# Third block of gathered rows transposed with all 128 rows, and a new order of the stages on every engine

## The chip, the cores and the metric

The kernel runs on one core of a Trainium2 chip. The metric is the device time of one execution in microseconds. Before the change the median of three runs is 314.1 us (313.82 to 314.38).

## What is computed

A macaron block on 2048 tokens of 128 features: a half-weighted mixture-of-experts layer, an attention over channels, and the same mixture-of-experts layer once more. The reference, cut to what matters:

```python
x = x + 0.5 * ffn(layernorm(x))
x = x + attn(layernorm(x))
x = x + 0.5 * ffn(layernorm(x))

def ffn(x):                      # E = 8 experts, top 2, capacity 320
    xn = xf * rsqrt(mean(xf * xf) + eps)
    topk_p, topk_i = top_k(softmax(xn @ router_w.T), 2)
    order = argsort(~sel, axis=1, stable=True)
    dispatch = order[:, :capacity]
    xg = xf[dispatch]
    eout = (silu(xg @ rg) * (xg @ ru)) @ rd
    routed = zeros.at[dispatch].add(eout * w * valid)
    shared = (silu(x @ sg) * (x @ su)) @ sd
    return shared + routed

def attn(x):                     # q, k, v from x; the softmax runs over channels
    z = softmax(einsum('byq,byk->bkq', q, k) / sqrt(d))
    return merge_heads(einsum('byz,bvy->bvz', z, v)) @ Wo.T
```

## The kernel before

The 2048 tokens are 16 tiles of 128, in 4 chunks of 4 tiles (512 tokens). Each of the two mixture layers is a list of units: the shared network of a chunk (8 hidden tiles of 128), or an expert (4 hidden tiles over its 320 gathered tokens). Layer 0 runs shared chunks 0 and 1, the 8 experts, shared chunks 2 and 3; layer 1 runs chunks 0, 1, the first four tiles of chunk 2, the 8 experts, the rest of chunk 2, chunk 3. One hidden tile of one unit is a slot; there are 128 of them, 16 shared, 32 expert, 16 shared in layer 0, then the same number in layer 1.

In slot n TensorE does the gate and up passes (`gate_up`, lines 446 to 476: six matmuls, since each operand is split into a high and a low part), ScalarE the silu (line 713), VectorE the product `hidden` (line 828), and TensorE, two slots later, `down` (lines 496 to 525; line 516 for shared units, 523 for experts, where one call shows as two matmuls). `gate_up(n)` waits for the hidden product of slot n-2.

Everything else is placed between the slots by hand. `TENSOR_STAGES`, `SCALAR_STAGES`, `VECTOR_STAGES` and `POOL_STAGES` (lines 23 to 90) list (half-slot, step, argument). Half-slot 2n is behind `gate_up(n)` on TensorE; half-slot 2n+1 is behind the silu, the hidden product or the `down` of that slot. Each engine runs its own list strictly in order, so a step that waits holds all behind it on that engine. POOL (GpSimd) has a plain order without slots. The steps:

- `ln`, `ln_var`: statistics of a chunk on VectorE (lines 839 to 849); `ffn_pow` on POOL: 1/sqrt; `apply`: the normalised chunk XN, on ScalarE (line 686), for chunk 0 on VectorE (line 885). `start` on VectorE prepares the router's weights and waits for the constants.
- `transpose` (lines 527 to 541, 719, 889): XN turned through PSUM into xT_hi and xT_lo. `route` (line 554): the router's logits. `rms`, `ffn_rms`: the router's scale.
- `best`, `choose`: top 2 and the mask; `rank` (lines 568 to 573 on TensorE, 941 on VectorE), `place` (949 to 963): each token's slot in its expert; `slot_map` (583, 970 to 978): the table of rows per expert. `gate` (lines 729 to 741): the gates, and a DMA of the chunk's rows to DRAM.
- `split(p)`: piece p of the 20 weight pieces. ScalarE rounds it to wgu_hi (line 717), and either POOL (line 1161, about 1.3 us) or VectorE (line 834, about 0.7 us) subtracts for wgu_lo; the pieces named in `POOL_STAGES` are POOL's. Pieces 0 to 3 are the shared network's, then two for each expert. They reach SBUF through a ring of 4, each when the low part four pieces back is done.
- `gather(l, e)` on POOL: three indirect DMAs (line 1173) fetch 128, 128 and 64 rows into xg, a ring of 6. `gathered`: three transposes on TensorE (lines 587 to 593), the high and low parts on ScalarE (746) and VectorE (987), slots and weights of the rows (990 to 994). It runs 1.5 slots ahead of its expert. `out_copy` and `out_turn` (line 599) bring the expert's output back, VectorE scales it (1017) into yw, a ring of 3, and `add_outputs` on POOL scatters it with three indirect DMAs (line 1187). xg is set to zero once at the start (line 1128).
- `combine`, `finish`: the scattered sums are read back and added.
- `a_...`: the attention of a chunk: `a_stats`, `a_var`, `attn_pow`, `a_apply`, `a_turn` (606), `a_gram` (617), `a_gq` (627), `a_kq` (634, 1043, 1046), `a_own`, `a_exp`, `a_norm`, `a_pv` (642), `a_mix` (650), `a_out` (657, 1080).
- `warm(count)` (line 494): matmuls of ones whose result nobody reads.

PSUM banks psM0 and psM1 are shared by all these steps; `take` waits until the last reader is done. `BLOCKS` is (0, 128), (128, 128), (256, 64): the row ranges of an expert's 320 rows.

## Time and profile before

| what | value |
|---|---|
| median of the runs | 314.1 us (313.82 to 314.38, 3 runs) |
| the profiled execution | 311.8 us, its span 310.0 us |
| TensorE (PE) busy | 294.3 us, 95% |
| VectorE (DVE) busy | 209.4 us, 68% |
| ScalarE (ACT) busy | 125.3 us, 40% |
| GpSimd (POOL) busy | 133.7 us, 43% |
| granted TensorE clock | 1.000 |

The span runs from the first to the last instruction. PE is TensorE's matmuls, PEld its weight loads, which overlap them. A row of a timeline gives the start in us, the duration, engine, line, operation, tiles and count; what stands in brackets is the idle time of the engine ahead of it and what ended it. Matmuls are pipelined: from start to start is what one costs, its own duration is longer.

### The profile page before, as it was taken

What the parts mean: (1) busy time and instruction counts of PE and PEld (TensorE: products, weight loads), DVE (VectorE), ACT (ScalarE), POOL (GpSimd) and SP (SyncE); (2) the same over time, 40 slices, a digit from 0 to 9 for tenths busy, and PEclk for the clock granted to TensorE, in tenths of its full rate; (3) what the DMA queues carried; (4) which work ended last, traced back from release to release, by engine and by line L of the source; (5) the groups of instructions that cost most, each with busy time, mean ns of one, the idle gap of its engine ahead of it and who ended that gap; (6) DMA issues with size and microseconds to landing.
All of it is one profiled execution on the core that took longest, in us unless ns stands there. A gap on an engine that the chain in (4) does not pass through costs nothing.

```text
span 310.0 us, 5573 instructions
## 1 busy us (share of the span) xinstructions
PE 294.3 (95%) x1877; PEld 253.2 (82%) x1877; DVE 209.4 (68%) x749; ACT 125.3 (40%) x284; POOL 133.7 (43%) x153
## 2 busy tenths in 40 slices
PE   2878999999999999999989999999999999999996
PEld 0567888788888888889877889888898888888886
DVE  4999999576565543675779889966445555553474
ACT  2645453444433332255553563343233343333221
POOL 7666132884777763030114120210775577745000
PEclk9999999999999999999999999999999999999999
DMA  7479843493111110620001000111121012100462
GB/s 216 183 233 346 270 132 81 110 313 119 49 44 43 45 38 28 201 71 3 0 0 34 3 2 0 38 36 37 39 43 37 34 45 44 42 32 30 143 185 86
DMA packets 25935, 26.62 MB, mean 86 GB/s; under 512 B 2866, under 2 KB 19380, under 8 KB 25780
## 3 DMA queue, kind: packets, MB, share of 16 engines
q1 hardware_dynamic: 18052, 18.49, 18.7%
q0 software_dynamic: 3072, 5.31, 6.3%
q10 hardware_dynamic: 4784, 2.48, 2.8%
q8 instruction: 15, 0.25, 0.3%
q14 instruction: 12, 0.10, 0.1%
HBM read 16.25 MB, written 10.01 MB: 85 GB/s over the span
## 4 chain that ended last, share of the span: by engine, by line
PE 83%; DVE 12%; DMA 2%; issue 1%; POOL 1%; ACT 1%; DVEq 0%
PE psD L516 15%; PE psD L523 11%; PE psG L441 8%; PE psU L441 7%; PE psU L443 7%; PE psG L442 7%; PE psU L442 7%; PE psG L443 7%; PE psM L592 2%; PE psM L554 2%; PE psM L599 2%; DVE stat L839 1%; PE psM L617 1%; DMA X<-x 1%; PE psM L516 1%; DMA xg<-rows,slot_row 1%
## 5 line engine op out<-in xcount | busy, mean ns | idle before, releaser
L713 ACT ACTIVATE S<-psG 128x512 f32<-128x512 f32 (+1 forms) x127 | 65.6, 517 | 130.1 <-PE psU L443 129.6
L828 DVE TENSOR_TENSOR Hd<-S,psU 128x512 f32<-128x512 f32 (+1 forms) x127 | 73.9, 582 | 57.6 <-ACT S L713 53.3
L516 PE MATMUL psD<-wd,Hd 128*128 128x128 f32 x480 | 64.7, 276 | 0.0
L516 PEld LDWEIGHTS psD<-wd,Hd 128*128 128x128 f32 x480 | 61.7, 191 | 3.6
L1173 POOL DMA_INDIRECT xg<-rows,slot_row x48 | 45.9, 956 | 36.3 <-DMA rows<-XN 14.1
L1187 POOL DMA_INDIRECT sums<-yw,home x48 | 46.0, 958 | 30.7 <-DVE yw L1017 18.9
L523 PE MATMUL psD<-Hd,wd 128*128 128x320 f32 x128 | 44.6, 432 | 0.0
L1134 POOL TENSOR_TENSOR rstd<-var_eps,mhalf 128x4 f32<-128x4 f32 x11 | 11.5, 1045 | 60.8 <-DVE var_eps L849 60.8
L441 PE MATMUL psG<-xgT_hi,wgu_hi 128*128 128x320 f32 x64 | 32.3, 505 | 0.3 <-DVE Hd L828 0.2
L441 PE MATMUL psG<-xT_hi,wgu_hi 128*128 128x512 f32 (+1 forms) x67 | 32.2, 480 | 0.0
L442 PE MATMUL psU<-xT_lo,wgu_hi 128*128 128x512 f32 (+1 forms) x67 | 25.8, 385 | 0.0
L441 PE MATMUL psU<-xT_hi,wgu_hi 128*128 128x512 f32 (+1 forms) x67 | 25.8, 385 | 0.0
L443 PE MATMUL psU<-xT_hi,wgu_lo 128*128 128x512 f32 (+1 forms) x67 | 25.8, 384 | 0.0
L442 PE MATMUL psG<-xT_lo,wgu_hi 128*128 128x512 f32 (+1 forms) x67 | 25.8, 384 | 0.0
L443 PE MATMUL psG<-xT_hi,wgu_lo 128*128 128x512 f32 (+1 forms) x67 | 25.7, 384 | 0.0
L1017 DVE TENSOR_SCALAR yw<-psM,wsl 128x128 f32<-128x128 f32 (+1 forms) x48 | 13.7, 342 | 13.2 <-PE psM L599 13.2
L523 PEld LDWEIGHTS psD<-Hd,wd 128*128 128x128 f32 x128 | 21.2, 189 | 0.5
L686 ACT ACTIVATE XN<-X,shift,rstd 128x128 f32<-128x128 f32 x44 | 18.1, 484 | 5.2 <-POOL shift L1135 5.2
L441 PE MATMUL psU<-xgT_hi,wgu_hi 128*128 128x320 f32 x64 | 19.9, 311 | 0.0
L443 PE MATMUL psU<-xgT_hi,wgu_lo 128*128 128x320 f32 x64 | 19.8, 310 | 0.0
L442 PE MATMUL psG<-xgT_lo,wgu_hi 128*128 128x320 f32 x64 | 19.8, 309 | 0.0
L443 PE MATMUL psG<-xgT_hi,wgu_lo 128*128 128x320 f32 x64 | 19.7, 308 | 0.0
(158 smaller groups left out, 525.6 us busy)
## 6 DMA issues: line engine op xcount, KB each, us to landing
raw<-w_gate_up SPq DMA_DIRECT2D x20, 256.0 KB, 4.0
sums<-zeros SPq DMA_DIRECT2D x16, 256.0 KB, 6.5
sums<-sums SPq DMA_DIRECT2D x16, 256.0 KB, 3.2
rows<-XN ACTq DMA_DIRECT2D x8, 262.0 KB, 3.6
...
xg<-rows,slot_row POOLq DMA_INDIRECT x48, 2.6
sums<-yw,home POOLq DMA_INDIRECT x48, 2.2
```

The source lines that it names most:

```text
L441: pe.matmul(ps[:, c0:c1], wgu_hi[:, o:o + P], hi, start=True, stop=False)
L442: pe.matmul(ps[:, c0:c1], wgu_hi[:, o:o + P], lo, start=False, stop=False)
L443: mm = pe.matmul(ps[:, c0:c1], wgu_lo[:, o:o + P], hi, start=False, stop=True)
L516: mm = pe.matmul((psM[0] if late else psD[u % 2])[:, tokens], Hd[:, n % H_RING, tokens], wd[:, ht * P:(ht + 1) * P], start=(k == 0 and t i ...
L523: mm = pe.matmul(psD[u % 2][:, 0:N], wd[:, ht * P:(ht + 1) * P], Hd[:, n % H_RING, 0:N], start=(k == 0), stop=(k == tiles - 1))
L686: ins = act.activation(XN[:, t, 0:H], X[:, t, :], ACT.Identity, bias=shift[:, k, t:t + 1], scale=rstd[:, k, t:t + 1])
L713: act.activation(S[:, n % 2, 0:N], psG[n % 2][:, 0:N], ACT.Silu).then_inc(silu_done, 1)
L828: dve.tensor_tensor(Hd[:, n % H_RING, 0:N], S[:, n % 2, 0:N], psU[n % 2][:, 0:N], ALU.mult)\
L1017: ins = dve.tensor_scalar(yw[0:n, g % YW_RING, j, :], psM[1][0:n, j * P:(j + 1) * P], wsl[0:n, g % XG_RING, j:j + 1], None, ALU.mult)
L1134: then(pool.tensor_tensor(rstd[:, k, ts], var_eps[:, k, ts], mhalf[:], ALU.pow))
L1173: pool.indirect_dma_start(out=xg[0:n, g % XG_RING, j, :], out_offset=None, in_=rows_dram[l], in_offset=bass.IndirectOffsetOnAxis(ap=slot_r ...
L1187: pool.indirect_dma_start(out=sums_dram[l], out_offset=bass.IndirectOffsetOnAxis(ap=home[0:n, g % XG_RING, j:j + 1], axis=0), in_=yw[0:n, ...
```

## The change

Two things. First, in `gathered` on TensorE the third transpose takes all 128 rows of the third block instead of its 64, and writes 128 columns of PSUM instead of 64; lines 746 and 987 still read 320 columns. Rows 64 to 127 of that block hold the zeros of the start. The loads and the other transposes are as before.

Second, the four lists are replaced. No step but `warm` is added or dropped. The `warm` calls of 3 and 10 at the start and of 3 and 5 at half-slots 126 and 127 go, one of 6 at 127 comes. POOL's pieces were 0 to 6, 8, 9, 13, 16, and are now 0 to 4, 6, 7, 10, 11, 18, 19; VectorE has the other nine. The lists' old and new entries that the text speaks of:

```diff
 TENSOR_STAGES
-    (-57, "warm", 3), (-57, "transpose", 0), (-15, "warm", 10), (-13, "transpose", 1), (-5, "route", 0),
-    (1, "rank", 0), (2, "transpose", 2), (3, "route", 1), (8, "rank", 1), (9, "slot_map", 0), (11, "transpose", 3),
+    (-52, "transpose", 0), (-13, "route", 0), (-11, "transpose", 1), (1, "rank", 0), (3, "route", 1),
+    (3, "transpose", 2), (8, "rank", 1), (9, "slot_map", 0), (10, "route", 2), (13, "transpose", 3), (13, "rank", 2),
...
-    (25, "slot_map", 3), (115, "a_turn", 0), (115, "a_gram", 0), (116, "a_gq", 0), (119, "a_gram", 1),
-    (121, "a_turn", 1), (121, "a_kq", 0), (124, "a_gq", 1), (125, "a_kq", 1), (125, "a_pv", 0), (126, "a_mix", 0),
-    (126, "a_turn", 2), (126, "warm", 3), (126, "a_out", 0), (126, "a_gram", 2), (126, "a_pv", 1), (126, "a_gq", 2),
-    (126, "a_mix", 1), (126, "a_kq", 2), (126, "a_out", 1), (127, "transpose", 4), (127, "warm", 5),
-    (127, "route", 4), (130, "rank", 4), (131, "a_pv", 2), (133, "a_mix", 2), (133, "transpose", 5),
-    (134, "route", 5), (134, "a_out", 2), (135, "a_gram", 3), (135, "a_turn", 3), (135, "rank", 5), (136, "a_gq", 3),
+    (14, "slot_map", 1), (15, "route", 3), (20, "rank", 3), (21, "slot_map", 2), (24, "slot_map", 3),
+    (115, "a_turn", 0), (115, "a_gram", 0), (117, "a_gq", 0), (118, "a_kq", 0), (119, "a_gram", 1),
+    (119, "a_turn", 1), (120, "a_gq", 1), (121, "a_kq", 1), (124, "a_pv", 0), (125, "a_turn", 2), (125, "a_mix", 0),
+    (126, "a_out", 0), (126, "a_gram", 2), (126, "a_pv", 1), (126, "a_gq", 2), (126, "a_mix", 1), (127, "a_out", 1),
+    (127, "a_kq", 2), (127, "transpose", 4), (127, "warm", 6), (128, "route", 4), (129, "a_pv", 2), (130, "rank", 4),
+    (131, "transpose", 5), (133, "a_mix", 2), (134, "a_out", 2), (135, "route", 5), (136, "a_gram", 3),
...
-    (152, "route", 7), (154, "rank", 7), (155, "slot_map", 6), (158, "slot_map", 7),
+    (149, "slot_map", 5), (150, "transpose", 7), (152, "route", 7), (155, "rank", 7), (156, "slot_map", 6),
+    (159, "slot_map", 7),
 SCALAR_STAGES
...
-    (144, "a_mix", 3), (146, "gate", 5), (147, "apply", 7), (151, "transpose", 7), (152, "gate", 6), (157, "gate", 7),
+    (143, "a_mix", 3), (147, "gate", 6), (150, "apply", 7), (151, "transpose", 7), (156, "gate", 7),
 VECTOR_STAGES
-    (-27, "ln", 0), (-23, "ln_var", 0), (-17, "apply", 0), (-11, "ln", 1), (-11, "ln_var", 1), (-11, "transpose", 0),
-    (-8, "ln", 2), (-8, "rms", 0), (-7, "ln_var", 2), (-7, "rms", 1), (-6, "start", 0), (-5, "ln", 3), (-4, "rms", 2),
-    (-3, "ln_var", 3), (-3, "best", 0), (-3, "choose", 0), (-3, "transpose", 1), (-2, "rank", 0), (3, "transpose", 2),
+    (-103, "start", 0), (-27, "ln", 0), (-25, "ln_var", 0), (-21, "ln", 1), (-19, "ln_var", 1), (-16, "apply", 0),
+    (-11, "ln", 2), (-11, "transpose", 0), (-11, "ln_var", 2), (-11, "ln", 3), (-10, "rms", 0), (-5, "rms", 1),
+    (-5, "rms", 2), (-4, "ln_var", 3), (-3, "best", 0), (-3, "choose", 0), (-2, "transpose", 1), (0, "rank", 0),
+    (1, "place", 0), (4, "best", 1), (5, "choose", 1), (5, "split", 5), (6, "transpose", 2), (7, "rank", 1),
...
-    (107, "combine", 0), (109, "a_stats", 0), (109, "a_var", 0), (110, "combine", 1), (112, "a_stats", 1),
-    (114, "a_var", 1), (115, "combine", 2), (117, "combine", 3), (119, "a_stats", 2), (121, "a_kq", 0),
-    (122, "a_var", 2), (122, "a_own", 0), (124, "a_exp", 0), (124, "a_norm", 0), (124, "a_kq", 1), (124, "a_own", 1),
+    (107, "combine", 0), (108, "a_stats", 0), (109, "a_var", 0), (111, "combine", 1), (112, "a_stats", 1),
+    (112, "a_var", 1), (114, "combine", 2), (115, "a_stats", 2), (116, "a_kq", 0), (117, "a_own", 0),
+    (118, "a_var", 2), (121, "a_exp", 0), (121, "a_norm", 0), (122, "combine", 3), (123, "a_kq", 1),
+    (123, "a_own", 1), (124, "a_exp", 1), (125, "a_norm", 1), (125, "a_out", 0), (125, "ln", 4), (125, "ln_var", 4),
...
-    (156, "place", 7), (158, "slot_map", 7), (245, "finish", 0), (247, "finish", 1), (249, "finish", 2),
-    (254, "finish", 3),
+    (156, "place", 7), (157, "slot_map", 7), (243, "finish", 0), (246, "finish", 1), (249, "finish", 2),
+    (253, "finish", 3),
 POOL_STAGES
-    ("ffn_pow", 0), ("split", 0), ("ffn_pow", 1), ("ffn_pow", 2), ("split", 1), ("ffn_rms", 0), ("split", 2),
-    ("split", 3), ("ffn_rms", 1), ("split", 4), ("ffn_pow", 3), ("split", 5), ("ffn_rms", 2), ("split", 6),
-    ("ffn_rms", 3), ("split", 8), ("split", 9), ("gather", 0, 0), ("gather", 0, 1), ("split", 13), ("gather", 0, 2),
-    ("split", 16), ("gather", 0, 3), ("add_outputs", 0, 0), ("gather", 0, 4), ("add_outputs", 0, 1), ("gather", 0, 5),
+    ("ffn_pow", 0), ("ffn_pow", 1), ("split", 0), ("ffn_pow", 2), ("ffn_rms", 0), ("split", 1), ("ffn_rms", 1),
+    ("split", 2), ("split", 3), ("ffn_pow", 3), ("ffn_rms", 2), ("split", 4), ("split", 6), ("split", 7),
+    ("ffn_rms", 3), ("split", 10), ("split", 11), ("gather", 0, 0), ("gather", 0, 1), ("gather", 0, 2),
+    ("gather", 0, 3), ("gather", 0, 4), ("add_outputs", 0, 0), ("split", 18), ("split", 19), ("gather", 0, 5),
+    ("gather", 0, 6), ("add_outputs", 0, 1), ("add_outputs", 0, 2), ("gather", 0, 7), ("add_outputs", 0, 3),
...
-    ("gather", 1, 3), ("gather", 1, 4), ("add_outputs", 1, 0), ("add_outputs", 1, 1), ("gather", 1, 5),
-    ("add_outputs", 1, 2), ("gather", 1, 6), ("gather", 1, 7), ("add_outputs", 1, 3), ("add_outputs", 1, 4),
+    ("gather", 1, 2), ("gather", 1, 3), ("add_outputs", 1, 0), ("gather", 1, 4), ("add_outputs", 1, 1),
+    ("gather", 1, 5), ("gather", 1, 6), ("add_outputs", 1, 2), ("gather", 1, 7), ("add_outputs", 1, 3),

 gathered, TensorE
-                for j, (r0, n) in enumerate(BLOCKS):
-                    mm = pe.transpose(ps[:, r0:r0 + n], xg[0:n, g % XG_RING, j, 0:H], ident[0:n, 0:n])
+                for j in range(NB):
+                    mm = pe.transpose(ps[:, j * P:(j + 1) * P], xg[:, g % XG_RING, j, 0:H], ident)
```

## Rows read from the trace of the kernel before

**Rows 1.** The page's first part: busy us, share of the span, instructions.

```profile
PE 294.3 (95%) x1877; PEld 253.2 (82%) x1877; DVE 209.4 (68%) x749; ACT 125.3 (40%) x284; POOL 133.7 (43%) x153
```

**Rows 2.** The page's fourth part: the chain that ended last, by engine.

```profile
PE 83%; DVE 12%; DMA 2%; issue 1%; POOL 1%; ACT 1%; DVEq 0%
```

**Rows 3.** Timeline of TensorE, 65 to 80 us, in the experts of layer 0.

```profile
65.07 0.70 PE L523 MATMUL psD<-Hd,wd 128*128 128x320 f32 x2
...
65.92 0.14 PEld L592 LDWEIGHTS psM<-cst,xg 64*128 64x128 f32 x1 [0.17 <-issue]
...
66.38 0.31 PE L442 MATMUL psG<-xgT_lo,wgu_hi 128*128 128x320 f32 x1
...
67.11 0.70 PE L523 MATMUL psD<-Hd,wd 128*128 128x320 f32 x2
...
67.80 0.31 PE L442 MATMUL psG<-xgT_lo,wgu_hi 128*128 128x320 f32 x1
...
71.37 0.49 PE L599 MATMUL psM<-cst,oT 128*128 128x128 f32 x3
...
71.69 0.70 PE L523 MATMUL psD<-Hd,wd 128*128 128x320 f32 x2
```

**Rows 4.** Timeline of all engines, 0 to 22 us.

```profile
4.28 0.49 DVE L855 BATCH_NORM_STATS2 stat<-X 128x6 f32<-128x128 f32 x2 [2.76 <-DMA X<-x]
...
8.48 0.86 DVE L839 BATCH_NORM_STATS2 stat<-X 128x6 f32<-128x128 f32 x4
...
9.10 3.57 PE L494 MATMUL psD<-ones 128*128 128x512 bf16 x10
...
13.70 1.27 POOL L1161 TENSOR_TENSOR wgu_lo<-raw,wgu_hi 128x512 fp32r<-128x512 f32 x1
...
13.91 1.09 DVE L872 TENSOR_SCALAR msq<-mv 128x4 f32<-128x4 f32 x1
...
14.50 0.36 PE L441 MATMUL psG<-xT_hi,wgu_hi 128*128 128x256 f32 x1
...
18.94 0.19 PE L568 MATMUL psM<-mask,tri 128*128 128x32 bf16 x1 [2.07 <-DVE mask L930]
```

**Rows 5.** Timeline of TensorE, 21 to 62 us.

```profile
28.25 0.19 PE L568 MATMUL psM<-mask,tri 128*128 128x32 bf16 x1 [0.91 <-DVE mask L930]
...
58.26 0.61 PE L592 MATMUL psM<-cst,xg 128*128 128x128 f32 x3 [0.59 <-DMA xg<-rows,slot_row]
...
60.07 0.38 PE L441 MATMUL psG<-xgT_hi,wgu_hi 128*128 128x320 f32 x1
```

**Rows 6.** Timeline of POOL: first gathers of both layers, first scatter of layer 1.

```profile
52.30 1.17 POOL L1173 DMA_INDIRECT xg<-rows,slot_row  x1 [8.47 <-DVE slot_row L976]
...
217.21 1.04 POOL L1173 DMA_INDIRECT xg<-rows,slot_row  x1 [14.09 <-DMA rows<-XN]
...
237.65 1.01 POOL L1187 DMA_INDIRECT sums<-yw,home  x1 [2.03 <-DVE yw L1017]
```

**Rows 7.** Timeline of TensorE, 134 to 184 us: attention and the hand-over.

```profile
150.13 0.61 PE L627 MATMUL psM<-wa,gram 128*128 128x128 f32 x4
...
158.59 0.71 PE L627 MATMUL psM<-wa,gram 128*128 128x128 f32 x4 [0.46 <-ACT pv L766]
...
163.16 1.24 PE L494 MATMUL psD<-ones 128*128 128x512 bf16 x5
164.82 0.28 PE L554 MATMUL psM<-wr_parts,xT_hi 128*128 128x16 f32 x1 [0.42 <-DVE xT_lo L900]
...
165.74 0.48 PE L441 MATMUL psG<-xT_hi,wgu_hi 128*128 128x512 f32 x1
...
176.22 0.28 PE L554 MATMUL psM<-wr_parts,xT_hi 128*128 128x16 f32 x1 [0.43 <-DVE xT_lo L900]
```

**Rows 8.** The page's fifth part, POOL's gathers: busy, mean ns of one, idle before.

```profile
L1173 POOL DMA_INDIRECT xg<-rows,slot_row x48 | 45.9, 956 | 36.3 <-DMA rows<-XN 14.1
```

**Rows 9.** Timeline of TensorE, 213 to 300 us: the transposes of expert 5, layer 1.

```profile
256.75 0.58 PE L592 MATMUL psM<-cst,xg 128*128 128x128 f32 x3
```

More of the change, by code:

```diff
@@ L36 @@
+    (136, "a_turn", 3), (137, "a_gq", 3), (137, "rank", 5), (138, "a_kq", 3), (139, "transpose", 6),
+    (139, "slot_map", 4), (141, "route", 6), (142, "a_pv", 3), (143, "a_mix", 3), (144, "a_out", 3), (145, "rank", 6),
+    (149, "slot_map", 5), (150, "transpose", 7), (152, "route", 7), (155, "rank", 7), (156, "slot_map", 6),
+    (159, "slot_map", 7),
 )
 SCALAR_STAGES = (
-    (-86, "split", 0), (-74, "transpose", 0), (-36, "apply", 1), (-26, "split", 1), (-8, "split", 2),
-    (-3, "transpose", 1), (-2, "split", 3), (-1, "apply", 2), (4, "transpose", 2), (4, "split", 4), (8, "split", 5),
@@ L50 @@
-    (144, "a_mix", 3), (146, "gate", 5), (147, "apply", 7), (151, "transpose", 7), (152, "gate", 6), (157, "gate", 7),
+    (-132, "split", 0), (-124, "transpose", 0), (-33, "split", 1), (-22, "apply", 1), (-15, "split", 2),
+    (-13, "transpose", 1), (-11, "split", 3), (-7, "apply", 2), (1, "split", 4), (4, "split", 5), (6, "transpose", 2),
+    (7, "split", 6), (8, "gate", 0), (9, "gate", 1), (11, "split", 7), (12, "apply", 3), (13, "transpose", 3),
+    (15, "split", 8), (17, "split", 9), (19, "split", 10), (20, "gate", 2), (21, "gate", 3), (24, "split", 11),
@@ L54 @@
-    (-8, "ln", 2), (-8, "rms", 0), (-7, "ln_var", 2), (-7, "rms", 1), (-6, "start", 0), (-5, "ln", 3), (-4, "rms", 2),
-    (-3, "ln_var", 3), (-3, "best", 0), (-3, "choose", 0), (-3, "transpose", 1), (-2, "rank", 0), (3, "transpose", 2),
-    (3, "best", 1), (5, "place", 0), (5, "choose", 1), (7, "rank", 1), (7, "slot_map", 0), (9, "place", 1),
-    (9, "split", 7), (11, "best", 2), (11, "choose", 2), (13, "rms", 3), (13, "rank", 2), (13, "transpose", 3),
-    (14, "slot_map", 1), (16, "place", 2), (17, "best", 3), (17, "choose", 3), (20, "rank", 3), (20, "split", 10),
@@ L69 @@
-    (137, "a_kq", 3), (137, "slot_map", 4), (137, "a_own", 3), (139, "a_exp", 3), (139, "transpose", 6),
-    (139, "a_norm", 3), (140, "place", 5), (140, "best", 6), (141, "choose", 6), (144, "rank", 6), (144, "a_out", 3),
-    (144, "ln", 7), (145, "ln_var", 7), (145, "slot_map", 5), (146, "place", 6), (148, "rms", 7),
-    (150, "transpose", 7), (151, "best", 7), (152, "choose", 7), (154, "rank", 7), (155, "slot_map", 6),
-    (156, "place", 7), (158, "slot_map", 7), (245, "finish", 0), (247, "finish", 1), (249, "finish", 2),
@@ new lines @@
+    (132, "a_out", 2), (133, "ln", 6), (134, "ln_var", 6), (134, "best", 5), (135, "choose", 5), (136, "rms", 6),
+    (137, "rank", 5), (137, "a_kq", 3), (138, "a_own", 3), (138, "slot_map", 4), (139, "transpose", 6),
+    (139, "a_exp", 3), (139, "a_norm", 3), (140, "best", 6), (141, "place", 5), (144, "choose", 6), (145, "a_out", 3),
+    (145, "rank", 6), (146, "ln", 7), (146, "ln_var", 7), (147, "rms", 7), (147, "slot_map", 5), (149, "place", 6),
+    (150, "transpose", 7), (152, "best", 7), (153, "choose", 7), (153, "rank", 7), (155, "slot_map", 6),
```

44 lines of the change are left out of this document (19 added, 25 removed).

## Prediction

> **What bounds the kernel now.** I read the page's busy part first: TensorE works 95% of the span, the next engine 68% [rows 1]. The chain that ended last says the same by place: 83% of it is TensorE, 12% VectorE, 2% DMA [rows 2]. So a microsecond of TensorE work saved inside the long loops is a microsecond of the span, and what others do counts only where TensorE waits for them. The timeline of TensorE then gives the few places where it does wait: 2.07 us for the first mask at 18.94 [rows 4]; 0.91 us for the second mask at 28.25 and 0.59 us for the first gathered rows at 58.26 [rows 5]; in the hand-over between the layers 0.46 us twice (158.59, and again 1.6 us later) and 0.42 us (164.82), and 0.43 us at 176.22 [rows 7]. The reader is to see there that before 60 us the chain runs through VectorE and the first gather, and that from 62 to 150 and from 222 us on nothing but TensorE's own work stands in the way.
>
> **Part 1, the third transpose (line 592).** With the block's 64 rows, the weight load of the third transpose does not run ahead as the others do: it starts at 65.92 after 0.17 us in which its queue stood [rows 3]. The whole price comes out by comparing two stretches of the same two-step `down` and the gate pass behind it. With the transposes between: 65.07 to 66.38, 1.31 us. Without: 67.11 to 67.80, 0.69 us. So three transposes cost 0.62 us. The turn of the expert's output (line 599) is three transposes whose weights all have 128 rows: 71.37 to 71.69, 0.32 us [rows 3]. A third block with 128 rows should be like these: 0.30 us less, 16 times. The first of the 16 lies on the gather's chain and is counted there; 15 x 0.30 = 4.5 us. Bounds: 0.62 us is the most that could go and 0.32 the least it could become, so not above 16 x 0.30 = 4.8; if the row count was not the reason, nothing goes, and the 64 more columns would cost up to half of one 0.107 us transpose each, 16 x 0.05 = 0.9 us lost. I take 4.5, because the stood queue belongs to the 64-row load alone. Rows 64 to 127 of the third block are zeros from the memset at the start, and line 746 reads 320 columns as before, so nothing else is added.
>
> **Part 2, start to first expert.** Moved: `start` goes ahead of `ln` 0, `ln` and `ln_var` 1 ahead of `apply` 0; the 3 and 10 warm matmuls are gone; `route` 0 goes ahead of `transpose` 1; ffn_pow 1 ahead of split 0 on POOL. Costs: `ln` 0 began at 4.28 [rows 4]; five small operations ahead of it are some 0.5 us, and it waits for the constants too, so about 5.1. `ln` 1 must have its rows; the trace shows only that they were there by 8.48 [rows 4], which bounds a wait there by 0 and about 1.5 us. Gains: shared operations stop behind POOL's splits. Example: the split of 13.70 lasts 1.27 us, and the msq operation of 13.91 lasts 1.09 for four elements a partition [rows 4]. Such holds on the chain to 28 us (XN, msq, gap, choice, gap, blk_row) sum to some 4 us. In the new order POOL does pow and rms work where VectorE normalises, and `ln_var` 3 ends about 1.2 us earlier than before; the first mask then comes 0.7 to 1.9 us earlier, by whether a split falls beside gap and mask. Pieces 5, 8, 9 instead of 7, 10 on VectorE ahead of slot_map 3 cost one more split, some 0.7 us. slot_map 3 no longer stands behind a `down` of 0.9 us on TensorE, and POOL's splits 10 and 11 end before the table is there.
>
> From the first gather to the first expert pass the chain is fixed: 52.30 to 60.07, 7.8 us [rows 5, 6]. It starts when VectorE has the slot table, so what VectorE gains is what the expert gains. I take 1.8 us plus the 0.2 us of its cheaper transposes = 2.0. Bounds: all the waits up to there gone, 2.07 + 0.91 + 0.59 plus the 0.3 behind it, 3.9 us; below, one us lost, if `ln` 1 waits its 1.5 us and the holds move instead of going. After 60 us POOL's split 13 no longer meets the small operations of `gathered` 0, worth 0.3 us of a 0.39 us gap at 61.8; bound 0 to 0.4.
>
> The ten warm matmuls of 9.10 took 3.57 us, 0.36 each, where five of 163.16 took 1.24 [rows 4, 7]: part of them ran at the lower of the two levels, 1.2 GHz, although the granted clock reads full all along. Without them the first gate passes, which run from 14.50 to the wait that ends at 18.94, thus to 16.87 [rows 4], may run at that level and take up to 2.1 us longer. Their cover is the 2.07 us wait that follows. With the mask 1.2 us earlier only 0.9 of cover is left, so up to 1.2 us can come back; this is in the lower bound.
>
> **Part 3, hand-over between the layers.** The attention stages of chunks 0 and 1 sit some half-slots to 5 half-slots earlier, `route` 4 goes behind the first gate pass, and 3 + 5 warm matmuls become 6. Before, from the end of gate pass 62 (150.13) to gate pass 64 (165.74) there are 15.6 us [rows 7]. In it: gq 1 and kq 1 (0.9 us, now earlier), `route` 4 (0.92 us: 164.82 to 165.74), three warms (0.7, at the rate of the five), waits 0.6 + 0.6 (pitch beyond the normal, idle 0.46 each), five warms and the wait behind (1.6). The new order by the durations of these rows: pv 0, down, turn 2, mix 0 (2.2 us), gate pass 63 (1.45), out 0 (0.9), and from there the longer of two strands. VectorE adds the chunk, statistics 0.86 + 0.6, POOL 1.3, ScalarE 1.65, transposes 0.45, copies 0.6 + 0.6: gate pass 64 some 11.6 us behind pass 62. Adding the 0.9 and 0.92 that only moved, 13.4 against 15.6: 2.2 gained; I take 2.0. The six warms (1.3 us) fit into the wait for those two copies. Bounds: 3.5 if both strands close up, below nothing (one us lost) if VectorE, which now waits for kq 0 ahead of the hidden product of slot 58, holds the passes behind it. The cover there is thin: 2.2 us of TensorE work against 2.0 us of VectorE's.
>
> The waits of 176.22, 180 and 222 (0.59, 0.28, 0.24 beyond the normal pitch) are loosened: `route` 5 goes behind a `down`, gate 7 ahead of a silu, so that the last rows reach DRAM 1.7 us sooner, while slot_map 7 goes behind a `down`. Of 1.1 us I take 0.5, bounds 0 and 1.1. The end (finish 0 to 3) moves one or two half-slots on VectorE, which is idle there over 1 us a slot: nothing.
>
> **Sum.** 4.5 + 2.0 + 0.3 + 2.0 + 0.5 = 9.3 us. The profiled execution took 311.8 us; 302.5 follows. The median of the runs, 314.1, lies 2.3 above it, so 304.8.
>
> **Rivals.**
> *No row effect.* Only the order counts: 4.8 us gained, 0.9 lost to columns: 310.2. Against it stand the stood load and the 0.32 us of line 599.
> *The order gives nothing*, each wait being replaced by the next, since VectorE stays the chain to 28 us and has one split more: only the 4.5: 309.6.
> *Everything closes up:* 4.8 + 3.9 + 0.4 + 3.0 + 1.0 = 13.1: 301.0.
> *Slower, POOL becomes the bound of the experts.* An indirect DMA holds POOL 0.96 us and 0.30 pass to the next [rows 8], so three gathers and three scatters are 7.5 us per expert against TensorE's 6.63, soon 6.33. What hides it is POOL's lead. In layer 1 the new list puts gather 4 behind scatter 0 and gather 5 behind scatter 1. From 217.21 four gathers end at 232.3, scatter 0 waits for 237.65 less 0.5 [rows 6], then 3.8 us each: gather 5 lands at about 253.8; its transposes stood at 256.75 [rows 9], now 255.3. 1.5 us are left. From the point where a gather lands later than that, each expert costs 1.2 us more; five experts in each of two layers are 12 us, and 311.8 - 9.3 + 12 + 2.3 = 316.8. For it: the small lead. Against: the sum above shows it positive everywhere, and in layer 0 gather 7 even comes 5 us earlier.
>
> The Trainium skill, page "SBUF — State Buffer", section "Who interferes with whom", holds that a VectorE operation with two SBUF inputs blocks fully against a GpSimd one that reads SBUF. The 1.09 us of msq is such a hold, though it has one input. It would make every split left among small operations cost up to 1.3 us, which is why I stay at the middle of the first term.
>
> **Chances.** Forecast 60%, own range 302.5 to 307.5; order gives nothing 17%; no row effect 10%; everything closes up 9%; slower 4%. To hold 8 in 10 the range takes most of the two cases above and half of the one below: 302.0 to 309.8. This kernel's measurement can tell about 0.2% from no change. Faster by more than that 93%, within it 3%, slower 4%.
>
> **What would show it.** In the new trace the third transpose starts 0.11 us behind the second, without a stood load, and the stretch from `down` to the second gate pass is 1.0 instead of 1.31. The first mask stands near 17.5 instead of 18.94, the first gather near 50.5, the first expert pass near 58. Gate pass 64 follows pass 62 by less than 14 us. It is wrong if the expert period stays 6.63, if POOL never waits in the experts, or if the first mask comes later than before.

## The result and the profile after

The kernel after takes 304.38 us (median of 4 executions, 304.28 to 304.51), the kernel before, on the same chip, 313.96 (311.01 to 314.38). The ratio is 0.9733, 95% interval 0.9695 to 0.9771. The forecast was 304.8, range 302.0 to 309.8. The profiled executions lie closer together than the medians: 311.82 us before, 304.28 after, so 7.5 us and not 9.6. Both numbers need an explanation.

| | before | after |
|---|---|---|
| median of the runs | 313.96 us | 304.38 us |
| profiled execution, span | 311.82, 310.0 us | 304.28, 302.5 us |
| spread of the executions | 3.4 us | 0.2 us |

Page of the kernel after, its first part and the engines of its chain, beside [rows 1, 2]:

```profile
PE 286.4 (95%) x1862; PEld 252.2 (83%) x1862; DVE 205.8 (68%) x749; ACT 125.6 (42%) x284; POOL 132.9 (44%) x153
...
PE 85%; DVE 9%; DMA 2%; issue 1%; POOL 1%; ACT 0%; ACTq 0%; DVEq 0%
```

TensorE has lost 7.9 us of busy time, but part of that is warm matmuls which stood in waits. The chain has moved from VectorE (12% to 9%) to TensorE.

Timeline of TensorE in the experts of layer 0 after, beside [rows 3]:

```profile
63.54 0.70 PE L523 MATMUL psD<-Hd,wd 128*128 128x320 f32 x2
64.08 0.49 PE L592 MATMUL psM<-cst,xg 128*128 128x128 f32 x3
64.33 0.39 PE L441 MATMUL psG<-xgT_hi,wgu_hi 128*128 128x320 f32 x1
64.56 0.31 PE L442 MATMUL psG<-xgT_lo,wgu_hi 128*128 128x320 f32 x1
...
69.57 0.49 PE L599 MATMUL psM<-cst,oT 128*128 128x128 f32 x3
69.90 0.70 PE L523 MATMUL psD<-Hd,wd 128*128 128x320 f32 x2
```

From `down` to the gate pass's second matmul it is now 1.02 us (63.54 to 64.56) instead of 1.31, and the three transposes of gathered rows last 0.49 us, as those of line 599 do.

Timeline of all engines at the start after, beside [rows 4]:

```profile
4.74 0.23 DVE L1087 CAST tri<-cst 128x128 bf16<-128x128 f32 x1 [3.22 <-DMA wr<-w_router]
...
5.24 0.48 DVE L855 BATCH_NORM_STATS2 stat<-X 128x6 f32<-128x128 f32 x2
...
7.05 0.86 DVE L839 BATCH_NORM_STATS2 stat<-X 128x6 f32<-128x128 f32 x4
...
12.48 0.15 DVE L872 TENSOR_SCALAR msq<-mv 128x4 f32<-128x4 f32 x1
...
13.84 0.56 PE L441 MATMUL psG<-xT_hi,wgu_hi 128*128 128x256 f32 x1
...
14.42 0.41 PE L443 MATMUL psG<-xT_hi,wgu_lo 128*128 128x256 f32 x1
...
16.33 2.52 POOL L1161 TENSOR_TENSOR wgu_lo<-raw,wgu_hi 128x512 fp32r<-128x512 f32 x2
16.42 1.24 DVE L930 TENSOR_TENSOR mask<-choice 128x32 bf16<-128x32 f32 x1
...
17.27 0.28 PE L443 MATMUL psU<-xT_hi,wgu_lo 128*128 128x256 f32 x1
17.72 0.19 PE L568 MATMUL psM<-mask,tri 128*128 128x32 bf16 x1 [0.17 <-DVE mask L930]
...
21.04 1.69 POOL L1161 TENSOR_TENSOR wgu_lo<-raw,wgu_hi 128x512 fp32r<-128x512 f32 x1
21.53 1.42 DVE L961 TENSOR_TENSOR blk_row<-blk_hot,row_no 128x192 f16<-128x192 f16 x1
...
23.60 0.50 PE L441 MATMUL psG<-xT_hi,wgu_hi 128*128 128x512 f32 x1 [0.98 <-DVE Hd L828]
```

The first mask is at 17.72 (18.94 before), and TensorE waits only 0.17 us for it. Two things ate the rest. The mask operation, 0.19 us when nothing disturbs it, took 1.24 beside POOL's splits, which started just ahead of it; and a new wait of 0.98 us has appeared at 23.60, where gate pass 3 needs a hidden product that stands on VectorE behind `place` 0, whose last operation took 1.42 us beside POOL's split 4. The passes from 13.84 on, 0.41 us long each (14.42), run at the lower level of TensorE's clock, 1.2 GHz; at 17.27 the same matmul takes 0.28.

Timeline of POOL (first gather) and TensorE (transposes and first expert passes) after, beside [rows 5, 6]:

```profile
51.68 1.16 POOL L1173 DMA_INDIRECT xg<-rows,slot_row  x1 [1.43 <-DVE slot_row L976]
```

```profile
57.31 0.52 PE L592 MATMUL psM<-cst,xg 128*128 128x128 f32 x3 [0.41 <-DMA xg<-rows,slot_row]
...
59.03 0.39 PE L441 MATMUL psG<-xgT_hi,wgu_hi 128*128 128x320 f32 x1 [0.31 <-DVE xgT_lo L987]
...
60.80 0.39 PE L441 MATMUL psG<-xgT_hi,wgu_hi 128*128 128x320 f32 x1
```

Timeline of TensorE in the hand-over after, beside [rows 7]:

```profile
146.13 0.48 PE L441 MATMUL psG<-xT_hi,wgu_hi 128*128 128x512 f32 x1
...
154.25 0.71 PE L627 MATMUL psM<-wa,gram 128*128 128x128 f32 x4 [0.46 <-ACT pv L766]
...
157.98 0.66 PE L540 MATMUL psM<-cst,XN 128*128 128x128 f32 x4 [0.35 <-DVE X L1080]
158.47 1.46 PE L494 MATMUL psD<-ones 128*128 128x512 bf16 x6
160.19 0.47 PE L441 MATMUL psG<-xT_hi,wgu_hi 128*128 128x512 f32 x1 [0.26 <-DVE xT_lo L900]
```

From the start of gate pass 62 (146.13) to that of gate pass 64 it is 14.1 us; before it was 17.1. Of the 3.0 us, 1.8 are work that only moved across: gq 1 and kq 1 now stand ahead of pass 62, `route` 4 behind pass 64. The wait for pv (0.46) is still there.

Where the 7.5 us lie, read as the start of the same gate pass in both traces, before less after:

| gate pass | before | after | gained so far | since the row above |
|---|---|---|---|---|
| first of the experts, layer 0 | 60.08 | 59.03 | 1.05 | 1.05 |
| the second | 62.31 | 60.80 | 1.51 | 0.46 |
| behind the last expert of layer 0 | 113.20 | 109.81 | 3.39 | 1.88 (7 transposes, 0.27 each) |
| slot 80, four slots ahead of layer 1's experts | 215.12 | 210.03 | 5.09 | 1.70 |
| first of the experts, layer 1 | 225.17 | 219.52 | 5.64 | 0.55 |
| behind the last expert of layer 1 | 277.81 | 270.28 | 7.53 | 1.89 (7 transposes) |

### The profile page after: what moved, and what is told of

It is laid out like the page before. It is cut to its first block, busy times and chain, and to the rows that moved or that the text cites. A ratio compares the mean times of both kernels' runs of the same rounds, so it can differ in the third digit from the quotient of the medians.

```text
span 302.5 us, 5544 instructions
## 1 busy us (share of the span) xinstructions
PE 286.4 (95%) x1862; PEld 252.2 (83%) x1862; DVE 205.8 (68%) x749; ACT 125.6 (42%) x284; POOL 132.9 (44%) x153
## 4 chain that ended last, share of the span: by engine, by line
PE 85%; DVE 9%; DMA 2%; issue 1%; POOL 1%; ACT 0%; ACTq 0%; DVEq 0%
PE psD L516 16%; PE psD L523 11%; PE psG L441 8%; PE psU L441 7%; PE psU L443 7%; PE psG L442 7%; PE psU L442 7%; PE psG L443 7%; PE psM L592 2%; PE psM L599 2%; PE psM L554 1%; PE psM L617 1%; PE psM L657 1%; DVE stat L839 1%; DMA wr<-w_router 1%
## 5 line engine op out<-in xcount | busy, mean ns | idle before, releaser
L441 PE MATMUL psG<-xgT_hi,wgu_hi 128*128 128x320 f32 x64 | 29.8, 465 | 0.3 <-DVE xgT_lo L987 0.3
L1161 POOL TENSOR_TENSOR wgu_lo<-raw,wgu_hi 128x512 fp32r<-128x512 f32 x11 | 15.1, 1381 | 18.1 <-ACT wgu_hi L717 18.1
L442 PE MATMUL psU<-xgT_lo,wgu_hi 128*128 128x320 f32 x64 | 19.8, 309 | 0.0
```

Source lines behind the costliest of these rows:

```text
L441: pe.matmul(ps[:, c0:c1], wgu_hi[:, o:o + P], hi, start=True, stop=False)
L442: pe.matmul(ps[:, c0:c1], wgu_hi[:, o:o + P], lo, start=False, stop=False)
L1161: pool.tensor_tensor(wgu_lo[:, cols], raw[:, p % RAW_RING, :], wgu_hi[:, cols].bitcast(F32), ALU.subtract)\
```

## The experiments

Medians are compared with the kernel before measured beside them on the same chip: 312.8 us for the first four (13 executions), 312.98 for the next four (17), 312.25 for the last four (11). The chips differ: before was at 313.96 beside the first result.

### The transposes alone, and the order alone

**e1_rows_alone**, an edit of before:

```diff
-                for j, (r0, n) in enumerate(BLOCKS):
-                    mm = pe.transpose(ps[:, r0:r0 + n], xg[0:n, g % XG_RING, j, 0:H], ident[0:n, 0:n])
+                for j in range(NB):
+                    mm = pe.transpose(ps[:, j * P:(j + 1) * P], xg[:, g % XG_RING, j, 0:H], ident)
```

> The kernel before with the 128-row third transpose alone; its lists are untouched. Theory A (each of the 16 groups gives 0.27 us, as the steps between gate passes show, and TensorE is the only bound in the experts): span 310.0 - 4.3 = 305.7. Theory B (the old order of POOL takes part of it back): gather 7 of layer 0 was issued at 99.99 to 102.55 and lands near 105.1, just ahead of its transposes at 105.4; with seven groups 0.27 us shorter TensorE is there at 103.4 and waits some 1.7 us: span about 307.4, with a wait for the gathered rows ahead of the eighth transposes.

Measured: 310.71 us (309.11 to 312.22, 10 executions), ratio 0.9927, interval 0.9892 to 0.9961. **e2_order_alone** is the kernel after with the same lines turned back:

> The changed kernel with the 64-row third transpose back; the new lists stay. If the row count is the reason for the steps of 0.27 us per expert: span 302.5 + 4.3 = 306.8, expert period 6.63 again. If the new order caused them: 302.5. With e1 it gives the sum of the two parts: 7.5 if they add up, less in e1 + e2 where the one needs the other.

Measured: 308.57 us (308.35 to 309.20), ratio 0.9845, interval 0.9792 to 0.9897. Put into the new order, the rows are thus worth 308.57 - 304.38 = 4.2 us (the second number is from another chip), 16 times 0.26; put into the old order, only 2.1. Part of that gap is the clock: e1 has two executions at a mean granted clock of 0.984, where before has none. Among those at 0.989 before has a median of 313.8 (8 executions) and e1 of 310.7 (6), which is 3.1. TensorE's timeline of e1 shows one place where the gain is lost:

```profile
104.60 0.70 PE L523 MATMUL psD<-Hd,wd 128*128 128x320 f32 x2
105.89 0.52 PE L592 MATMUL psM<-cst,xg 128*128 128x128 f32 x3 [0.59 <-DMA xg<-rows,slot_row]
```

The next gate pass comes 0.8 us late (3.02 us behind the one ahead of it, where the other experts have 2.24), since the rows of expert 7 are: POOL goes from indirect DMA to indirect DMA there with 0.30 us between, and in the old list its gather 7 stands behind the scatters of expert 3. In the new list it stands ahead of them, and nothing waits. That is the mechanism of my fourth rival, and it was there, with the old order. Theory B had it at the right place and too large, 1.7 us for the 0.59 of the row. Some 0.3 us of the difference between 4.2 and 3.1 stay open.

### What the 64-row operand costs

**e3_third_twice**, the kernel after with the last block turned by two 64-row transposes, each writing its own 64 columns:

```diff
-                for j in range(NB):
+                for j in range(NB - 1):
                     mm = pe.transpose(ps[:, j * P:(j + 1) * P], xg[:, g % XG_RING, j, 0:H], ident)
+                for k in range(2):
+                    mm = pe.transpose(ps[:, 256 + 64 * k:320 + 64 * k], xg[0:64, g % XG_RING, 2, 0:H], ident[0:64, 0:64])
```

> The changed kernel with the third block's 64 rows turned twice, one behind the other, in two columns ranges: two 64-row operations side by side. If what costs is the passage from 128 rows to 64 and back, paid once per group: as e2 plus 16 x 0.06 to 0.1 for one more operation, span 307.8 to 308.4. If every 64-row operation costs its 0.27 us by itself: 302.5 + 2 x 4.3 = 311.1, and a second stood weight load in each group.

Measured: 309.45 us (309.37 to 309.98), ratio 0.9881, interval 0.9827 to 0.9934. That is 0.9 us over e2, 0.055 for each of the 16 added transposes, which is half of one of 0.107: its 64 columns and nothing more. The timelines of TensorE and its weight loads, e2 first, then e3:

```profile
64.95 0.59 PE L592 MATMUL psM<-cst,xg 128*128 128x128 f32 x3
...
65.27 0.14 PEld L592 LDWEIGHTS psM<-cst,xg 64*128 64x128 f32 x1 [0.17 <-issue]
...
65.47 0.41 PE L441 MATMUL psG<-xgT_hi,wgu_hi 128*128 128x320 f32 x1
```

```profile
64.16 0.38 PE L592 MATMUL psM<-cst,xg 128*128 128x128 f32 x2
64.47 0.20 PEld L594 LDWEIGHTS psM<-cst,xg 64*128 64x128 f32 x2 [0.17 <-issue]
64.47 0.34 PE L594 MATMUL psM<-cst,xg 64*128 64x64 f32 x2
...
64.74 0.42 PE L441 MATMUL psG<-xgT_hi,wgu_hi 128*128 128x320 f32 x1
```

From the first transpose to the gate pass it is 0.52 us with one 64-row load, 0.58 with two, and 0.25 in the kernel after (64.08 to 64.33 there). The price of 0.27 us is paid once for going from 128 rows to 64 and back, not for each 64-row operation. This is what the Trainium skill's page "TensorEngine Tiling (Array Packing)", section "Key Properties", leads one to expect (a change of mode drains the engine). The rule of the Trainium skill's page "TensorE: Matmul & The Clock Gate", section "LDWEIGHTS (loading the stationary operand)", that a load's time goes by its columns, would by itself have made e2 and the kernel after as good as equal. It says nothing of a changeover: the 64-row load itself takes no longer than the others (0.14 us), and what costs is the 0.17 us ahead of it and the delay behind.

### The warm matmuls of the start, and the clock

**e4_warm_back**, an edit of after:

```diff
-    (-52, "transpose", 0), (-13, "route", 0), (-11, "transpose", 1), (1, "rank", 0), (3, "route", 1),
+    (-57, "warm", 3), (-52, "transpose", 0), (-15, "warm", 10), (-13, "route", 0), (-11, "transpose", 1), (1, "rank", 0), (3, "route", 1),
```

> The changed kernel with the warm matmuls of 3 and 10 at the start back, ahead of route 0. In it the passes of slot 0 take 13.85 to 17.4 us at the lower clock, and the mask comes at 17.72. If the mask is what TensorE waits for there: passes end near 16.0, and the span stays 302.5 to 302.7, unless the ten delay route 0 (3.6 us from 10.0 end at 13.6, ready at 11.4): then the mask comes up to 2.2 us later and the span is up to 2 us longer. If the lower clock is what sets the start: 1 us shorter.

Measured: 306.12 us (305.76 to 307.58), ratio 0.9765, interval 0.9713 to 0.9817. The time by stretches of e4 and then of the kernel after (columns: window; width; busy us and count of PE, PEld, DVE, ACT, POOL; granted clock; DMA share; GB/s):

```profile
14.00:21.00 7.00, 5.21 (x45) 4.85 (x43) 6.12 (x27) 4.35 (x10) 6.92 (x8) 0.94 0.44 108
21.00:28.00 7.00, 7.00 (x28) 6.27 (x28) 6.76 (x30) 1.46 (x3) 1.27 (x2) 0.57 0.96 324
28.00:35.00 7.00, 7.00 (x57) 6.15 (x56) 5.36 (x15) 3.90 (x12) 1.32 (x2) 1.00 1.05 395
```

```profile
14.00:21.00 7.00, 6.83 (x45) 6.33 (x45) 6.73 (x32) 4.87 (x10) 6.92 (x8) 1.00 0.42 104
21.00:28.00 7.00, 6.02 (x40) 4.96 (x39) 6.86 (x27) 3.00 (x8) 3.25 (x3) 1.00 0.98 332
28.00:35.00 7.00, 7.00 (x61) 6.43 (x60) 6.73 (x34) 4.02 (x12) 1.36 (x2) 1.00 1.08 369
```

In e4 the granted clock is 0.57 of full on the mean from 21 to 28 us: with the warm matmuls the clock was up early, TensorE then stood 1.77 us waiting for the mask, and behind that some 6.8 us ran at 1.2 GHz (the clock lost in the first two rows together). TensorE got through 28 matmuls there instead of 40. The mask itself came 1.5 us later than in the kernel after (19.20), because `route` 0 stands behind the ten.

Such a stretch is in nearly every execution of the kernels with warm matmuls at the start. The mean clock of an execution is below 0.996 in 55 of the 63 executions of before, e1, e4 and e10 beside the experiments, and in 1 of the 57 of the kernels without them. 37 of the 55 have 0.989 or less, which is the whole stretch; the other 18 have 0.994 or 0.995, about half of it. Of before, those at 0.999 or more took 311.06 to 311.97 us (5 executions), those at 0.989 from 312.67 to 314.35 (23, median 313.25). So the drop costs about 1.4 us over all chips. Within one chip it is 2.7, 1.7 and 1.8 us, but with only one, one and three executions at the full clock; in e4 it is 1.8 (307.5 to 305.76). The profiled execution of before (311.8, clock 1.0) is one without it. The drop thus accounts for 1.4 us or more of the 2.3 us between it and the median; the clocks of the three executions behind that median are not on record, so that it is the whole of it is not shown.

**e5_before_no_warm**: would before have gained by leaving them out?

```diff
-    (-57, "warm", 3), (-57, "transpose", 0), (-15, "warm", 10), (-13, "transpose", 1), (-5, "route", 0),
+    (-57, "transpose", 0), (-13, "transpose", 1), (-5, "route", 0),
```

> The kernel before with one edit: the two groups of warm-up matmuls at the start (3 and 10) are left out. Theory A: the early warm-ups raise the granted clock of TensorE before there is steady work, and in some executions it falls back to the lower level for a stretch, which is why the kernel before takes anything from 311.1 to 314.4 us. Without them the median is 310.5 to 311.5 us, executions lie within 1 us of each other, and the granted clock, once up, stays up. Theory B: the spread has nothing to do with them. Then the executions still lie 3 us apart and the median stays at 312.8 us, or rises by up to 1 us because the first gate passes run at the lower clock.

Measured: 312.41 us (311.54 to 314.29, 12 executions), ratio 0.9994, interval 0.9972 to 1.0016. Both theories are half wrong. The mean clock is 0.999 or 1.0 in all twelve, so the drop is tied to the warm matmuls; but the spread stays and nothing is gained. The trace shows what replaces it: the first gate passes run at 1.2 GHz, gate pass 1 starts 2.2 us later than in before, and 0.8 us of that is left at the end. In the old order the warm matmuls and what they bring about cancel.

**e9_after_again** is the kernel after, unchanged, on the chip of the last four.

> The kernel after, unchanged, to learn how far its executions lie apart and to stand beside the other three. Theory A: without warm-ups at the start the granted clock rises once and stays, and its executions lie within 1 us of each other, 304.2 to 305.2 us, with a granted clock of 1.0 in every one. Theory B: the narrow spread of 304.3 to 304.5 us was chance; executions lie 2 us or more apart, as those of the kernel before without its warm-ups did (311.5 to 314.3 us).

Measured: 304.86 us (304.70 to 305.51, 5 executions), ratio 0.9750, interval 0.9719 to 0.9781, clock 1.0 in every one: theory A, with one execution 0.3 us above its bound, and the two medians of the same kernel show how far chips differ. Its profiled execution (305.51) shows where executions of one kernel part. VectorE's timeline, where the kernel after had no wait at 7.05:

```profile
7.70 0.87 DVE L839 BATCH_NORM_STATS2 stat<-X 128x6 f32<-128x128 f32 x4 [0.68 <-DMA X<-x]
```

VectorE waits 0.68 us for the rows of chunk 1, and the first gate pass starts 0.66 us later (14.50, not 13.84). The profiled executions of e2, e7, e8 and e12 wait 0.38 to 0.78 us there, those of after and e6 not at all. With this wait and the clock, two sources of the spread are known. They do not explain all of it: e5 spreads over 2.8 us and e6 over 2.0 at full clock.

### The start and the hand-over, each turned back

**e10_start_back** is the kernel after with all four lists of layer 0 (below slot 100; POOL's up to its first attn_pow) from before; **e6_handover_back** is the kernel after with the rest of the four lists from before. Cut to the first lines that change in each:

```diff
 e10, TENSOR_STAGES
-    (-52, "transpose", 0), (-13, "route", 0), (-11, "transpose", 1), (1, "rank", 0), (3, "route", 1),
+    (-57, "warm", 3), (-57, "transpose", 0), (-15, "warm", 10), (-13, "transpose", 1), (-5, "route", 0),
...
 e6, TENSOR_STAGES
-    (115, "a_turn", 0), (115, "a_gram", 0), (117, "a_gq", 0), (118, "a_kq", 0), (119, "a_gram", 1),
+    (115, "a_turn", 0), (115, "a_gram", 0), (116, "a_gq", 0), (119, "a_gram", 1), (121, "a_turn", 1),
...
```

> The kernel after with everything of layer 0 ahead of slot 100, and POOL up to the attention's first power operation, in the order of the kernel before (its two groups of warm-ups among it); transposes with 128 rows and the hand-over as after. The gate passes' starts in the two traces give the start 1.5 us, so 305.9 us in an execution whose granted clock stays at 1.0. Theory A: most executions have the stretch at the lower clock that comes with the warm-ups, which costs 1.5 to 2 us more, so the median is 307.2 to 307.8 us. Theory B, my forecast's sum: the start is worth 2.3 us with no help from the clock: 306.7 us with executions within 1 us.

Measured: 308.24 us (306.72 to 308.91), ratio 0.9845, interval 0.9811 to 0.9880. Two executions kept the clock, 306.72 and 306.82; the four others, 308.15 to 308.91, did not. So the new start is worth 1.9 us with the clock undisturbed, and 3.4 us between the medians (308.24 - 304.86). Theory A was right on the mechanism and 0.4 us low; at full clock it had 305.9, 0.9 too low, for it left out what is lost at expert 7. The slices of TensorE's clock on its page:

```profile
PEclk9977999999999999999999999999999999999999
```

Its trace shows where the undisturbed part lies: 0.5 us ahead of the second expert pass, 0.9 us at expert 7, whose rows come late from POOL as in e1, and the start itself.

> The kernel after with the whole of layer 1 and the hand-over between the layers (slots 107 onwards, and POOL from the attention's first power operation on) in the order of the kernel before; start and transposes as after. My forecast gave 2.5 us to these slots together, so 306.9 us; the starts of the gate passes in the two traces give them 1.7 us between slots 64 and 115 and 0.5 us of it at the first gather of layer 1, so 306.1 to 306.6 us. Rival: the gain at the hand-over is only the start's gain passed on differently, and the time stays at 304.4 us.

Measured: 306.50 us (306.06 to 308.05), ratio 0.9812, interval 0.9784 to 0.9839. In its trace the gate passes before slot 60 stand within 0.1 us of the kernel after; from slot 84 on they are 1.80 us behind it, with 0.07 us ahead at the start: the hand-over and the rest of layer 1 are worth 1.9 us, as the expectation from the traces had it, and not the 2.5 of the forecast.

Together: 4.2 (e2) + 1.9 (e6) + 1.9 (e10) = 8.0 us, beside 7.5 in the traces, and 1.5 more for the clock: 9.5, beside 9.6 between the medians. These mix three chips, so agreement to 0.5 us is what they can show.

### Four attempts at the waits that are left

The expectations of these four call the silu with its hidden product the GELU.

**e7_table_early**, the reading of the fourth slot table ahead of a hidden product:

```diff
-    ..., (22, "split", 9), (25, "slot_map", 3), (25, "split", 12),
+    ..., (22, "split", 9), (24, "slot_map", 3), (25, "split", 12),
```

> The kernel after, with DVE's reading of the fourth slot table one slot earlier (24 instead of 25), ahead of its share of the GELU in that slot. Theory A: the first gathers wait for that reading, which DVE does 1.4 us after TensorE has given the table; they start 1.0 us earlier, the two waits of TensorE ahead of the first expert (0.56 and 0.47 us) go, and the time is 303.4 us. Theory B: with the gathers earlier, what is late next is the GELU held behind the reading or the eviction of the transposed rows, and no more than 0.3 us is left: 304.1 to 304.4 us.

Measured: 304.60 us (303.48 to 305.27), ratio 0.9725, interval 0.9700 to 0.9751: no gain. The table is read 1 us sooner, but the gather does not follow (POOL's timeline):

```profile
52.55 1.16 POOL L1173 DMA_INDIRECT xg<-rows,slot_row  x1 [1.54 <-issue]
```

It starts 3.7 us behind gate pass 12 (48.84), where the kernel after has 3.6. The gather also waits until the rows of block 3 are in DRAM; their store was issued at 46.57 and took 5.1 us. The wait for the table hid one for a transfer, which neither theory had named. That it is the store is read from the kernel's waits (line 1168), not shown by a run: the row names no releaser.

**e11_table_and_gate** moves that store too:

```diff
-    ..., (20, "gate", 2), (21, "gate", 3), (24, "split", 11),
+    ..., (20, "gate", 2), (20, "gate", 3), (24, "split", 11),
```

> The kernel after with DVE's reading of the fourth table at slot 24 instead of 25, and ScalarE's gate 3, which issues the store of block 3's rows, ahead of the GELU of slot 20. Moving the table alone left the first gather where it was: POOL then waited until 52.55 us for that store, issued at 46.57 us and 5.1 us long. Theory A: with the store issued 0.6 to 1.2 us earlier the first gather starts within 2.9 us of the start of gate pass 12 (3.60 in the kernel after), TensorE's wait of 0.56 us ahead of the transposes goes, and the time is 0.6 us below the kernel after in the same runs. Theory B: the store, among the weight loads, lands no earlier, and the time stays within 0.3 us of it.

Measured: 305.68 us (305.21 to 306.19), ratio 0.9775, interval 0.9743 to 0.9807: 0.8 us slower than e9. The store leaves at 45.88 instead of 46.47. But the hidden product of slot 20 waits for ScalarE (0.87 us at 46.98), `place` 3 is pushed into POOL's split of 49.42, and TensorE waits for its result. VectorE, then TensorE:

```profile
49.77 1.44 DVE L961 TENSOR_TENSOR blk_row<-blk_hot,row_no 128x192 f16<-128x192 f16 x1
```

```profile
51.26 0.36 PE L583 MATMUL psM<-blk_row,col_hot 128*128 128x24 f16 x8 [0.77 <-DVE blk_row L961]
```

**e8_three_moves**:

```diff
 VECTOR_STAGES
-    (1, "place", 0), (4, "best", 1), ... (25, "slot_map", 3)
+    (3, "place", 0), (5, "best", 1), ... (24, "slot_map", 3)
 POOL_STAGES
-    ("split", 2), ("split", 3), ("ffn_pow", 3),
+    ("ffn_pow", 3), ("split", 2), ("split", 3),
```

> The kernel after with three moves: the table read at slot 24; DVE's place 0 and best 1 two and one slots later, so that the GELU of slot 3 is not behind them; POOL's ffn_pow 3 ahead of splits 2 and 3, so that the mask of block 0 finds the port free. Theory A: the moves are worth 1.0, 1.15 and 0.3 us (the first gate passes run at the lower clock and end near 17.4 us, so no more than 0.3 of the 1.05 us of the mask is left), 302.0 us in all. Theory B: place 0 late delays slot map 0 and with it the gathers, the table's reading waits for its ranks, and the moves give under 0.5 us together: 303.9 us or more.

Measured: 304.78 us (303.88 to 307.69), ratio 0.9760, interval 0.9720 to 0.9801: theory B. VectorE's timeline shows the mask free of POOL, and the hold back a few operations later:

```profile
16.85 0.19 DVE L930 TENSOR_TENSOR mask<-choice 128x32 bf16<-128x32 f32 x1
...
21.61 2.30 DVE L958 TENSOR_TENSOR col_hot<-iota_p,col 128x1024 f16<-128x1024 f16 x1
```

In the kernel after col_hot takes 1.21 us. TensorE's wait at gate pass 3 is gone, and it waits 0.72 us for the second mask and 1.04 ahead of the first slot table's matmuls instead.

**e12_split4_on_vector** takes POOL's split away from the place of the hold:

```diff
 VECTOR_STAGES
-    (1, "place", 0), (4, "best", 1),
+    (1, "place", 0), (4, "split", 4), (4, "best", 1),
 POOL_STAGES
-    ("ffn_rms", 2), ("split", 4), ("split", 6),
+    ("ffn_rms", 2), ("split", 6),
```

> The kernel after with weight split 4 done by DVE behind the GELU of slot 1 instead of by POOL. In the kernel after POOL's split 4 runs over DVE's small operation on blk_row, which takes 1.42 us instead of 0.35. Theory A (what holds DVE is POOL's split, and DVE is the engine without idle time from 16 to 31 us): blk_row takes 0.35 us again, TensorE's wait of 1.15 us ahead of gate pass 3 shrinks to about 0.1 us, DVE pays 0.6 us for the split, and 0.4 to 0.5 us is left of the gain: 303.9 to 304.1 us. Theory B: the operation is long for another reason and stays at 1.4 us, so the split's 0.6 us is added: 305.0 us.

Measured: 304.59 us (304.41 to 304.93), ratio 0.9742, interval 0.9711 to 0.9773. Against e9 that is 0.3 us, within what the two intervals leave open. VectorE, then POOL:

```profile
21.96 0.35 DVE L961 TENSOR_TENSOR blk_row<-blk_hot,row_no 128x192 f16<-128x192 f16 x1
...
26.20 1.58 DVE L834 TENSOR_TENSOR wgu_lo<-raw,wgu_hi 128x512 fp32r<-128x512 f32 x1
```

```profile
25.95 1.29 POOL L1161 TENSOR_TENSOR wgu_lo<-raw,wgu_hi 128x512 fp32r<-128x512 f32 x1 [4.45 <-ACT wgu_hi L717]
```

blk_row is at 0.35 us again, which shows that POOL's split was the cause, and gate pass 3 starts 2.3 us behind pass 2 instead of 3.5. By gate pass 5 the gain is gone: POOL's next split meets VectorE's own (1.58 us instead of 0.68) and TensorE waits 0.54 us ahead of the slot table's matmuls. Why none of the four gets anywhere stands in one row, 16 to 31 us of the kernel after:

```profile
16.00:31.00 15.00, 13.85 (x101) 12.01 (x100) 14.54 (x52) 7.38 (x20) 8.24 (x8) 1.00 0.86 283
```

VectorE is busy for 14.54 of 15 us; some 2.1 of them are the two holds (1.24 and 1.42 us for operations of 0.19 and 0.35). What fits all four runs is that a wait of TensorE there is VectorE's total showing at one place or another, and moving pieces moves the wait. Less work or fewer holds over the whole stretch was not tried. No version here beats the kernel after by more than its own spread.

## Why the prediction was right, and where it was not

**The bound.** That a microsecond of TensorE's work in the loops is one of the span held: the gain grows by 0.27 us per expert and by nothing between them.

**Part 1** gave 0.30 us for each transpose; it is 0.27, so 15 of them are 4.05 us and not 4.5. Each of the two layers shows seven, 3.8 us of the 7.5, and with the first of each layer, which lies in the gathers' terms, e2 has 4.2. The stood queue ahead of the 64-row load was the right sign, and e3 shows that the cost belongs to the change of rows and back. The rival "no row effect" is out.

**Part 2** took 2.0 us up to the first expert and 0.3 behind it; 1.05 and 0.46 came. The mask moved 1.22 us, as forecast; `ln` 1 did not wait for its rows in this execution (7.05), while in e9 it did. The term that was mis-sized is the 1.8 us of VectorE's gain up to the slot table: the first gather starts only 0.62 us earlier (51.68 for 52.30, not near 50.5). I had counted the holds that go, some 4 us, and put the new ones only into the range. A hold on the mask and one on blk_row came, the second with a new wait of 0.98 us, and from then on VectorE had no idle time in which an earlier start could be kept. The step "what VectorE gains is what the expert gains" held, and a little more: from the gather to the first expert pass it is 7.35 us instead of 7.77, 0.42 less where I took 0.2, which puts that pass at 59.03 and not near 58.

I had feared up to 1.2 us for first passes at 1.2 GHz. They did run at it, to 16.8 us (0.41 us each instead of 0.28), and cost nothing here, because the mask came no sooner; the 0.17 us of idle time ahead of it is what was left of the cover. In e9, where they ran at it to the mask, no wait is left there and 0.13 us come back.

**Part 3** took 2.0 us for the hand-over and 0.5 for the loosened waits of layer 1, 2.5 in all; the traces have 1.70 and 0.55, together 2.25, of which one transpose, 0.3, belongs to part 1; e6 says 1.9. The order of the stages is as worked out, but the longer strand is not: from the end of pass 62 to pass 64 it is 12.6 us (147.62 to 160.19), where I had 11.6. From VectorE's add on, the operations along it take the 7.1 us that I gave them; between them lie 1.0 us that I had put at nothing, 0.3 of it where the transposes of 157.98 wait for VectorE's add of chunk 1. So the hand-over gave 1.2 us net of what moved, and the loosened waits gave more than I took: 0.5 between passes 64 and 80, where the wait of 176.22 is gone, and some 0.3 ahead of the first expert. Gate pass 64 follows pass 62 by 14.1 us; my mark, under 14, missed by 0.1. Of the two waits of 0.46 us one stayed.

**The sum** was 9.3 us on the profiled execution, and 7.5 came (4.05 + 1.05 + 0.46 + 1.70 + 0.28): 1.8 too much, half of it the start. Then I added the 2.3 us between the profiled execution of before and its median, as if the kernel after had to have them too. It has nearly none (304.28 profiled, 304.38 median). What lay behind most of the 2.3 is the drop of the clock behind the warm matmuls of the start (1.4 us or more, e4 and e5), and the change takes the warm matmuls out. I had these in the account only as a cost. For the rest of the 2.3 no run shows a cause. The two errors, -1.8 and +2.3, are of one size and opposite sign, which is why 304.8 came out so near 304.4. The prediction was right in its parts' order and mechanisms; that its number came out within 0.4 us is luck.

**The rivals.** "The order gives nothing" is refuted by e2, 4.2 us under before on the same chip. "Everything closes up" failed at the start; its sum also took 3.0 and 1.0 where the bounds of part 3 were 3.5 and 1.1. POOL never holds up an expert behind the first in the kernel after: POOL's timeline in layer 1 and TensorE's transposes of expert 5, beside [rows 6, 9],

```profile
210.89 1.04 POOL L1173 DMA_INDIRECT xg<-rows,slot_row  x1 [13.89 <-DVE slot_row L976]
...
231.72 1.01 POOL L1187 DMA_INDIRECT sums<-yw,home  x1 [6.14 <-DVE yw L1017]
```

```profile
250.00 0.49 PE L592 MATMUL psM<-cst,xg 128*128 128x128 f32 x3
```

show the first gather and those transposes 6.3 and 6.8 us earlier than before, at least as early as the kernel as a whole is there. But the rival was nearer than its 4%: with the old list and the shorter expert, e1 and e10 both lose 0.8 to 0.9 us at expert 7. POOL's new order is by these two traces part of why the 128 rows paid in full; POOL's list alone was not turned back.
